# Two layers on eight cores: where two loads stand in a queue, and the order of ScalarE's work in three stages

### Which function is being tuned?

```python
x = x + LN(attn0(LN(x)))   # gated delta rule, 16 heads of 128, sequence of 1024
x = x + LN(ffn0(LN(x)))    # gate, up, down from integer weights: (w - 128) * scale
x = x + LN(attn1(LN(x)))   # 16 heads of 16, rotary, causal softmax
x = x + LN(ffn1(LN(x)))    # 16 experts, top 4, and a shared one

def delta_rule_step(S, q, k, v, g, beta):     # attn0, after projection, convolution and silu
    S = S * exp(g)
    S = S + outer(k, (v - k @ S) * beta)
    return S, q @ S
# attn0's end: o * silu(gate), divided by its root mean square, @ W_o
```

### What was edited?

It has four parts. In SyncE's order, three loads that stood behind the whole loop are put ahead of the transfers of the inverse of step d+2: the two pieces of the down weight, and the rows of block 0, which still wait for the state update of step d+2 (`su_ready`). In the steady loop ScalarE does `copy_y` before the first tap of piece 0, and `copy_zt` before that of piece 3. In steps d+2 and d+3 ScalarE does two `make` each in place of three, the other two in step d+4, and TensorE waits for four pieces before `up` and for six before `down`. In QKV, ScalarE does `copy_parts(0)` and `act_lay` before the casts of item 1, and a part is copied before the middle cast of the item behind it; VectorE takes the low part of item x-1 and the rest of item x as before, but item 2 stands by itself.

```diff
 # SyncE
+                def rows_again(n):
+                    cs = NORM_BLOCKS[n]
+                    sp.wait_ge(su_ready.sem, su_ready.after(BACK[1] - 2 + n))
+                    sp.dma_start(X[:, cs[0]:cs[-1] + 1, :], ...).then_inc(x_again[n], 16)
...
                     if has(BLOCKS, s):
+                        if s == DRAIN + 2:
+                            sp.wait_ge(qk_silu.sem, qk_silu.after(FRONT[1]))
+                            sp.wait_ge(v_silu.sem, v_silu.after(FRONT[1]))
+                            ffn.load(sp, 4)
+                            ffn.load(sp, 5)
+                            rows_again(0)
                         inverse_to_memory(s)
                         inverse_from_memory(s)
...
-                sp.wait_ge(qk_silu.sem, qk_silu.after(FRONT[1]))
-                sp.wait_ge(v_silu.sem, v_silu.after(FRONT[1]))
-                ffn.load(sp, 4)
-                ffn.load(sp, 5)
-                for n, cs in enumerate(NORM_BLOCKS):
-                    sp.wait_ge(su_ready.sem, su_ready.after(BACK[1] - 2 + n))
-                    sp.dma_start(X[:, cs[0]:cs[-1] + 1, :], ...).then_inc(x_again[n], 16)
+                rows_again(1)
 # ScalarE, steady loop
-                    first_tap(s, 0)
                     if back:
                         copy_y(s)
+                    first_tap(s, 0)
...
                     if back:
                         scale_z(s)
-                    first_tap(s, 3)
                     if solve:
                         copy_level(s, 5)
                     if back:
                         copy_zt(s)
+                    first_tap(s, 3)
                     first_tap(s, 4)
 # ScalarE, steps d+2 to d+4
                     gate_to_silu(s)
-                    ff.make(act, 3 * (s - d - 2))
+                    ff.make(act, 2 * (s - d - 2))
                     copy_level(s, 5)
-                    ff.make(act, 3 * (s - d - 2) + 1)
+                    ff.make(act, 2 * (s - d - 2) + 1)
                     square_z(s)
-                    ff.make(act, 3 * (s - d - 2) + 2)
                     copy_level(s, 6)
                 ff.n1.act_lay(act, 0)
                 scale_qs(d + 4)
+                ff.make(act, 4)
                 copy_y(d + 4)
                 scale_z(d + 3)
                 copy_zt(d + 3)
                 gate_to_silu(d + 4)
+                ff.make(act, 5)
                 square_z(d + 4)
 # TensorE
-                pe.wait_ge(ffn.made, 6)
+                pe.wait_ge(ffn.made, 4)
                 ff.up(pe, 0)
...
+                pe.wait_ge(ffn.made, 6)
                 ff.down(pe, 0)
 # ScalarE, QKV
                 cast_hi(0)
                 cast_mid(0)
+                copy_parts(0)
+                n2.act_lay(act, 1)
                 cast_hi(1)
                 cast_mid(1)
-                copy_parts(0)
                 copy_parts(1)
-                n2.act_lay(act, 1)
-                for x in range(2, len(ITEMS)):
+                cast_hi(2)
+                cast_mid(2)
+                for x in range(3, len(ITEMS)):
                     cast_hi(x)
-                    if x > 2:
-                        cast_mid(x - 1)
-                    if x > 3:
-                        copy_parts(x - 2)
-                cast_mid(len(ITEMS) - 1)
-                copy_parts(len(ITEMS) - 2)
+                    copy_parts(x - 1)
+                    cast_mid(x)
                 copy_parts(len(ITEMS) - 1)
 # VectorE, QKV
-                for x in range(2, len(ITEMS)):
+                rotate(2)
+                take_rest(2)
+                for x in range(3, len(ITEMS)):
                     rotate(x)
-                    if x > 2:
-                        take_lo(x - 1)
+                    take_lo(x - 1)
                     take_rest(x)
```

More of the change, by code:

```diff
@@ L552, in inverse_from_memory @@
                     sp.dma_start(Xm[:, s % (RING - 1)], whole(A_x)).then_inc(x_in.sem, 16)
+                def rows_again(n):
+                    cs = NORM_BLOCKS[n]
+                    sp.wait_ge(su_ready.sem, su_ready.after(BACK[1] - 2 + n))
+                    sp.dma_start(X[:, cs[0]:cs[-1] + 1, :], A_input.rearrange("(c p) d -> p c d", p=P)[:, cs[0]:cs[-1] + 1, :]).then_inc(x_again[n], 16)
                 for n, cs in enumerate(FIRST_BLOCKS):
@@ L597, in on_sync @@
                             ffn.load(sp, 3)
-                sp.wait_ge(qk_silu.sem, qk_silu.after(FRONT[1]))
-                sp.wait_ge(v_silu.sem, v_silu.after(FRONT[1]))
-                ffn.load(sp, 4)
-                ffn.load(sp, 5)
-                for n, cs in enumerate(NORM_BLOCKS):
-                    sp.wait_ge(su_ready.sem, su_ready.after(BACK[1] - 2 + n))
-                    sp.dma_start(X[:, cs[0]:cs[-1] + 1, :], A_input.rearrange("(c p) d -> p c d", p=P)[:, cs[0]:cs[-1] + 1, :]).then_inc(x_again[n], 16)
+                rows_again(1)
             def on_pool(pool):
```

### What does the profiler show before the change?

One profiled execution on the slowest core, in us unless ns is written; L12 is line 12 of the kernel. 1 busy time (PEld: TensorE's weight loads), 2 busy tenths in 40 slices (PEclk: granted clock), 3 DMA queues, 4 the chain that ended last, 5 costly groups with the idle time before them and its releaser, 6 DMA issues. The chain is left out here.

```text
span 1059.8 us, 27812 instructions; the slowest of 8 cores (1051.8 to 1059.8 us)
## 1 busy us (share of the span) xinstructions
PE 922.9 (87%) x10036; PEld 760.7 (72%) x10036; DVE 686.6 (65%) x1799; ACT 670.6 (63%) x2005; POOL 504.5 (48%) x1410
## 2 busy tenths in 40 slices
PE   2787999999999999989899999998859896698697
PEld 2576877888887788878778888886747663344586
DVE  4766667677676777766777677763433745786444
ACT  2565787877878877786877778776634432565111
POOL 3545567754765765574575667557502431000100
PEclk9877999999999999999999999998978998799699
DMA  6202221112242122141212113122220203360600
GB/s 172 62 12 48 56 55 36 35 46 45 57 108 56 35 48 57 36 113 38 54 46 49 45 36 121 45 70 56 51 76 23 79 1 59 72 168 1 179 1 11
DMA packets 142704, 62.46 MB, mean 59 GB/s; under 512 B 62183, under 2 KB 137511, under 8 KB 142568
## 3 DMA queue, kind: packets, MB, share of 16 engines
q1 hardware_dynamic: 140120, 59.09, 22.0%
q10 hardware_dynamic: 2448, 1.60, 0.7%
HBM read 45.29 MB, written 11.27 MB: 53 GB/s over the span
## 5 line engine op out<-in xcount | busy, mean ns | idle before, releaser
L1064 DVE SCALAR_TENSOR_TENSOR dr_conv<-PS,dr_cw,dr_conv 128x256 f32<-128x256 f32 x576 | 276.7, 481 | 75.2 <-ACT dr_conv L797 64.5
L1329 PE MATMUL PS<-dr_Xh,dr_Wp 128*128 128x260 f32 x768 | 194.6, 315 | 10.1 <-DVE dr_conv L1064 9.9
L1329 PEld LDWEIGHTS PS<-dr_Xh,dr_Wp 128*128 128x128 f32 x768 | 138.7, 199 | 15.7 <-issue 11.0
L797 ACT ACTIVATE dr_conv<-PS,dr_cw 128x256 f32<-128x256 f32 x192 | 91.7, 477 | 72.7 <-PE PS L1329 69.4
L627 POOL TENSOR_TENSOR dr_Db<-dr_Db,dr_Dm 32x14 f32<-32x14 f32 (+6 forms) x448 | 114.3, 255 | 35.1
L623 POOL TENSOR_TENSOR dr_Dm<-dr_Db 32x14 f32<-32x14 f32 (+6 forms) x448 | 112.3, 251 | 30.2
L1329 PE MATMUL PS<-dr_Xl,dr_Wp 128*128 128x260 f32 x384 | 112.5, 293 | 0.0
L611 POOL TENSOR_TENSOR dr_Qsq<-dr_QK 128x512 f32<-128x512 f32 x32 | 33.3, 1039 | 158.7 <-ACT dr_QK L808 153.4
L217 POOL TENSOR_TENSOR n_rstd<-n_rstd,half 128x4 f32<-128x4 f32 (+1 forms) x6 | 5.8, 975 | 179.0 <-DVE n_rstd L162 179.0
L1329 PEld LDWEIGHTS PS<-dr_Xl,dr_Wp 128*128 128x128 f32 x384 | 76.6, 199 | 0.1
L1441 PE MATMUL PS<-ff_W,dr_ZT 128*128 128x256 f32 x256 | 63.6, 391 | 7.3 <-ACT dr_ZT L869 7.3
(11 more groups left out here) (291 smaller groups left out, 2454.8 us busy)
## 6 DMA issues: line engine op xcount, KB each, us to landing
dr_am<-dr_AM SPq DMA_DIRECT2D x32, 256.0 KB, 2.3
dr_Tm<-dr_t SPq DMA_DIRECT2D x32, 256.0 KB, 3.0
dr_Xm<-dr_x SPq DMA_DIRECT2D x32, 256.0 KB, 3.4
ff_W<-in_L_W_qkv SPq DMA_DIRECT2D x18, 256.0 KB, 6.3
he_ks<-he_KX SPq DMA_DIRECT2D x32, 96.0 KB, 2.6
ex_W_rest<-in_w SPq DMA_DIRECT2D x12, 256.0 KB, 5.7
ff_W<-in_L_W_ab SPq DMA_DIRECT2D x8, 256.0 KB, 4.2
ff_W<-in_L_W_o SPq DMA_DIRECT2D x4, 512.0 KB, 7.6
```

Source lines behind the costliest of these rows:

```text
L797: nc.scalar.activation(conv[:, pair % 2, kind, u, :], bank[g % 2][:, 1:1 + 2 * P], ACT.Copy, scale=cw[:, pair // (NC // 2) % 2, kind, u, 0 ...
L1064: nc.vector.scalar_tensor_tensor(out, src[:, 1 + j:1 + j + 2 * P], cw[:, pair // (NC // 2) % 2, kind, u, j:j + 1], out, ALU.mult, ALU.add) ...
L1329: last = nc.tensor.matmul(bank[g % 2][:, 0:n], w[:, k, kind, u * DK:(u + 1) * DK], x[:, k, at:at + n], start=(i == 0), stop=(i == 3 * KD - 1))
```

### How long did it take before?

| | |
|---|---|
| time, median of 3 executions | 1061.63 us (1061.49 to 1063.48) |
| the profiled execution: its time, its span | 1061.7 us, 1059.8 us (core 5, the slowest) |
| spans of the cores | 1051.8 to 1059.8 us |
| busy: TensorE, VectorE, ScalarE, GpSimd | 87%, 65%, 63%, 48% |
| stretch 30 to 700 us (steady loop): TensorE busy, granted clock | 622.42 of 670.00 us, 0.97 |
| stretch 764 to 785 us (step d+3 begins): the same | 10.04 of 21.00 us, 0.61 |
| stretch 866 to 914 us (QKV): the same | 14.22 of 24.00 us at 0.78, then 15.60 of 24.00 us at 0.86 |

### Did it help?

Run time went down by 3.0%.

The changed kernel takes 1031.2 us (median of 4 executions, from 1030.21), the kernel before, timed beside it, 1062.56 us. The ratio is 0.9698, 95% interval 0.9671 to 0.9724: 3.0% faster, 32 us of 1061.63. The time that this ratio gives, 1029.6 us, lies under the predicted range. One of the four executions took 1079.51 us, with the cores of one die at a lower granted clock (0.83 to 0.86), and is left out of the ratio.

The account below looks back on a forecast made before the run. The prediction took TensorE, busy for 87% of the span, to bound the kernel, its waits being the possible gain. It summed 10 + 1.5 + 1 + 7 + 3 = 22.5 us, from 1061.6 to 1039 us, range 1031 to 1048.

Parts of the forecast that it names:

- Last steps: 12.5 us predicted: Steps d+2 and d+3: earlier rows 10 us, faster TensorE clock 1.5 us, one weight conversion off the path 1 us.
- 10 us for the rows: Step d+3: rows X issued nine microseconds earlier land about when VectorE reaches the merge, ending TensorE's 10.96 us idle; 10 us.
- 1.5 for the clock: Around step d+3: 1 to 2 us more from a TensorE clock that sank to 0.61; summed as 1.5.
- 1 for a conversion: Step d+3: one weight conversion of 1.04 us leaves the path to the laid-out rows; 1 us.
- Steady loop: 3 us predicted: Output projection's 0.27 us wait per step for ZT goes, up to 8 us over 29 steps; counted as 3 us.
- a loss for level 6: Steady loop: piece 3's tap comes 2 us later and VectorE's level 6 stands behind it; gain counted 3, not 8 us.
- QKV: 7 us predicted: TensorE's 7.59 us wait before its second transposes goes; items 2 to 5 then meet VectorE's chain, so 7 us.
- the first scores should start 7 us earlier: After QKV: the first scores, which waited 7.96 us for rows of the heads, start 7 us earlier.
- The strongest way to the other side: Steady loop: late ScalarE taps make TensorE wait 0.8 us in 29 steps, 23 us, ending at 1063; chance of slower 0.05.

### Why was the prediction wrong in its size?

The prediction forecast 22.5 us less, 1039 us with 1031 as the lower bound, and the kernel gained 3.0%, 32 us, which gives 1029.6. The direction was right; two terms of the sum were too small, and in both something that the change does was put at nothing. The main cause of the outcome is that TensorE, which stays busy for the same 920 us or so, lost waits in three places: about 13 us in QKV and up to the end of the second attention, 11 to 12 us in the last hand-written steps, about 10 us in the steady loop.

**Last steps: 12.5 us predicted, 11 to 12 measured.** The prediction took 10 us for the rows, 1.5 for the clock and 1 for a conversion. It said that the rows of X, issued as soon as the state update allows, land when VectorE reaches its merge, and that the 11 us wait of TensorE goes. VectorE's wait of 10.32 us is gone and TensorE's is 0.65 us. The stretch from the last projection to the first `up` went from 94.2 to 82.4 us. With the three loads alone put back the wait was 10.04 us again, the stretch 92.3 us, and the kernel took 12.5 us more than the changed one by the ratios. Of the 9.9 us of the stretch 1.8 are the clock's, below, so the rows gave some 8 us of the 10. The loads' own transfers did no harm to those of the inverse: the read back of the inverse is issued 51.0 us after the last projection in the changed kernel and 51.6 us before, on the slowest cores.

**The clock's share, about 2 us.** Before the change TensorE did the product of the right sides in 2.08 us, after its wait, at 0.58 of the full clock in the 7 us from 778 us; in the changed kernel the same product takes 1.16 us on six cores and 2.08 on two. With the loads put back it took 2.08 us. From VectorE's merge to the first `up` each core took 29.9 us before, 29.4 with only the loads put back, 27.7 with the change (medians): 1.8 us of clock. The 0.5 us besides is what the conversion that left the path can have given, half of the 1 us predicted: TensorE's wait before the last transposes of the laid-out rows fell from 2.62 to 1.67 us, but not all of it came through to `up`. No run had the conversion's move alone.

**Steady loop: 3 us predicted, 10 measured.** The step that failed is the count of what the two moves do. The prediction took only the 0.27 us that TensorE stood before the output projection for ZT, and set a loss for level 6 against it. The tap that moved behind ZT also stood ahead of the copies of level 5, for which TensorE waited up to 0.5 us in the same step; those waits were 4.5 us in all, in a row that the prediction did not read. The loss was there: a wait of 7.9 us for level 6 came, where ZT's 7.1 and level 5's 4.5 went. And the copy of Y ahead of the tap of piece 0 was given nothing, though the wait for Yw stood there with 5.0 us; it fell to 2.8, and steps with no such wait in the list gained as well. A plain step went from 21.86 us to 21.53 with the tap alone, to 21.68 with the copy of Y alone, to 21.34 with both. Summed over 30 of the 31 steps (one scatters by 8 us between cores) that is 4.8, 5.2 and 9.9 us: the copy of Y, put at nothing, is worth half. As times of the kernel the two moves alone gave 3.8 us (1.8 to 5.9) and 2.8 us (0.5 to 4.9).

The Trainium skill, "TensorE: Matmul & The Clock Gate", section "Architectural detail: the array is 16× 32×32, not 1× 128×128", says that the queues of ScalarE and VectorE are strictly in order. By that rule each piece of work on ScalarE is also the release time of all behind it, and the trace agrees: one tap of 0.47 us, moved behind the two sets of copies, took away two waits of TensorE and made a third.

**QKV: 7 us predicted, 13 measured.** That the second pair of transposes of the normed rows would no longer wait 7.6 us was right; it waits 0.25 us. The failed step is "the first scores should start 7 us earlier": it followed TensorE's wait and treated what stands behind it as fixed. But the change also ordered ScalarE's copies of items 2 to 5, and the first scores waited 7.96 us for rows of the first two heads that SyncE may move only when item 3 is copied. With this order alone put back, SyncE idled 2.8 to 5.7 us between its two batches in place of 0.1, the first scores started 39.5 us into the stage in place of 35.1 (46.9 before the change), and QKV and attention took 120.9 us in place of 115.2. With the whole of ScalarE's order in QKV put back they took 128.1 us, 12.9 more, and the kernel 1041.96 us. So 7 us come from the layout and some 6 from the later items. Most of the 6 is the early release of the rows: with the copies early and the middle casts left late, the stretch took 116.2 us and the kernel had the changed one's time, ratio 0.9693 against 0.9698. The first scores then started at 37.5 us, held no longer by rows but by the end of QKV on the other engines; the middle casts, about 1 us, act on that second limit.

**The strongest way to the other side** was 0.8 us of new waits in each steady step, 23 us, which was to end at 1063 us. Against the prediction's own sum that is 1062, or 1065 without the 3 us for the loop. The new wait was 0.30 us in the mean (7.9 us in 26 steps), and 1.5 us in the worst, and more than that was taken away.

What stays open: the feed-forward and the end took 0.7 us more each after the change, without a change to their code. No run isolated it, and it is smaller than the differences between cores. Open are also the 4 us of the steady loop that no listed wait accounts for: that the two moves give them is shown, where in the step they lie only in part.

### What carries over to other kernels?

In a loop in which one engine gives several others their inputs in a fixed order, read all rows of the critical engine's waits for that stretch, not the first that the diff names: one 0.5 us instruction put behind two sets of copies moved three of them, and each short wait counts once per step. Give a move no zero because its wait is listed in few steps: the copy of Y gave 0.18 us in every plain step, where no wait for it is listed. When a wait goes, ask next which release the following wait hangs on; here it was a queue of transfers that had a gap between two batches, and the copies that closed it were worth most of 6 us, beside 7 for the wait itself. And look for loads whose target is free early but which stand behind unrelated transfers in an in-order queue: here 9 us of lateness cost about 10 us, the slower clock behind the wait included.

### What did the runs show of the hardware that was not expected?

SyncE's sixteen transfers of 96 KB took 10.26 us to issue, 0.64 us each, and the smaller ones among those behind them, 48 KB of queries, 0.6 us each too. The 32 transfers of the second batch, both sizes in turn, were issued from 877.90 to 901.58 us. TensorE was held by them only once on that core, for 3.92 us before the first scores.

TensorE's clock was already low when its wait began, on seven of the eight cores. In the changed kernel, with no idle time of more than 0.7 us near it, sixteen products took 3.61 us at 757.01 us, where the same sixteen take 1.95 us in the steady loop; the full speed was back 4 us later, at 761.27 us (on two cores not yet). Before it stood many products of 32 and 64 rows. The windows of that core show the granted clock (busy us and instructions of each engine, clock, share of DMA, GB/s):

```profile
737.00:756.60 19.60, 17.29 (x250) 14.52 (x247) 11.35 (x37) 12.89 (x40) 13.62 (x41) 1.00 0.44 116
756.60:763.50 6.90, 6.24 (x34) 5.66 (x34) 4.95 (x18) 3.99 (x18) 2.52 (x4) 0.75 0.25 74
```

The time by the rows and the granted clock agree: half speed, 1.2 of 2.4 GHz, for part of the second window. In the kernel before the dip came at the same place, on core 5 with this row:

```profile
763.96 3.38 PE L1346 MATMUL PS<-dr_S,dr_QK 128*128 128x128 f32 x16
```

The wait then added to it. On this core and four others the granted clock came back for 3.4 us at the start of the wait, fell again while TensorE stood still, and stayed low for some 6 us of work behind it; on two it stayed low throughout, and on one the products ahead of the wait ran at full speed (2.05 us) and the clock fell in the wait:

```profile
763.40:766.80 3.40, 3.40 (x17) 3.28 (x18) 0.00 (x0) 2.69 (x12) 1.46 (x3) 0.50 0.41 91
766.80:770.20 3.40, 0.55 (x5) 0.35 (x4) 0.00 (x0) 1.14 (x4) 0.00 (x0) 1.00 0.94 295
770.20:778.00 7.80, 0.00 (x0) 0.00 (x0) 4.32 (x17) 0.00 (x0) 0.83 (x1) 0.50 0.30 101
778.00:785.00 7.00, 6.70 (x30) 6.12 (x31) 1.57 (x5) 1.76 (x5) 0.17 (x1) 0.58 0.01 2
```
